# Three stages of a decoder kernel: the queue of a store, the engine of a rounding step, and where expert numbers are read into registers

### Which function is being tuned?

```python
# layer 0, feed-forward: top 4 of 16 experts
gate_up = jnp.einsum('th,ehd->etd', x, gate_up_proj) + gate_up_proj_bias[:, None, :]
gate, up = gate_up[..., ::2], gate_up[..., 1::2]
gate, up = jnp.minimum(gate, 7.0), jnp.clip(up, -7.0, 7.0)
glu = gate * jax.nn.sigmoid(gate * 1.702)
out = jnp.einsum('etd,edh->eth', (up + 1.0) * glu, down_proj) + down_proj_bias[:, None, :]

# layer 1, feed-forward: rounded activations, ternary weights, 704 hidden
def activation_quant(x):
    scale = 127.0 / jnp.clip(jnp.max(jnp.abs(x), axis=-1, keepdims=True), 1e-05, None)
    return jnp.clip(jnp.round(x * scale), -128, 127) / scale
hidden = jnp.square(jax.nn.relu(gate)) * up
return bitlinear(hidden, w_down)          # rounds hidden with activation_quant

# layers 2 and 3, keys and values
k_img = rms_norm(ctx_img @ Wk_img + bk_img, gk_img)
v_img = ctx_img @ Wv_img + bv_img
```

### Which lines change?

The store of the values moves from ScalarE's queue to SyncE's: for each item SyncE loads the context tile of four items on, waits until the values are laid out, stores them, and then stores the keys of two items back. In `phase_bit` the subtraction of the rounding constant moves from ScalarE to GpSimd, right behind the scaling. In `phase_experts0` both engines read expert numbers eight at a time, where the first of the eight is needed; the read ahead on TensorE is gone.

```diff
--- before.py
+++ after.py
@@ -1288,8 +1288,11 @@
 
     def sync(self, sp, step):
         for i in (2 * step, 2 * step + 1):
+            u = i % 2
             if i + 4 < self.ITEMS:
                 self.load(sp, i + 4)
+            sp.wait_ge(self.values_laid, i + 1)
+            sp.dma_start(self.vbd_dram[i // TILES][i % TILES], self.vbd[:, u, :]).then_inc(self.v_stored[u], 16)
             if i >= 2:
                 self.store_keys(sp, i - 2)
 
@@ -1298,6 +1301,7 @@
         self.store_keys(sp, self.ITEMS - 1)
         for u in range(2):
             sp.wait_ge(self.k_stored[u], 16 * (self.ITEMS // 2))
+            sp.wait_ge(self.v_stored[u], 16 * (self.ITEMS // 2))
 
     def gpsimd_setup(self, pool):
         pool.memset(self.vbd, 0.0).then_inc(self.made, 1)
@@ -1368,8 +1372,6 @@
             if u == 0:
                 square(i)
                 square(i + 1)
-            if i >= 1:
-                self.store_values(act, i - 1)
             if i >= 2:
                 act.wait_ge(self.v_stored[u], 16 * (i // 2))
             for b in range(2):
@@ -1378,16 +1380,6 @@
                     dst = self.vbd[SEQ * hh:SEQ * hh + SEQ, u, :].rearrange("p (b a h w) -> p b a h w", b=2, h=2, w=CV)
                     ins = act.activation(dst[:, b, :, hh, 0:CW], src, ACT.Copy)
             ins.then_inc(self.values_laid, 1)
-
-    def store_values(self, act, i):
-        u = i % 2
-        act.wait_ge(self.values_laid, i + 1)
-        act.dma_start(self.vbd_dram[i // TILES][i % TILES], self.vbd[:, u, :]).then_inc(self.v_stored[u], 16)
-
-    def scalar_end(self, act):
-        self.store_values(act, self.ITEMS - 1)
-        for u in range(2):
-            act.wait_ge(self.v_stored[u], 16 * (self.ITEMS // 2))
 
     def vector_setup(self, dve):
         dve.wait_ge(self.w_loaded, 16 * 12)
@@ -2244,6 +2236,10 @@
                         flat = h[:, t % 3, :, :].rearrange("p a c -> p (a c)")
                         pool.wait_ge(scaled, t + 1)
                         pool.tensor_scalar(flat, flat, col(scale, t), ROUND_MAGIC, ALU.mult, ALU.add).then_inc(h_scaled, 1)
+                        pool.wait_ge(h_scaled, t + 1)
+                        if t >= 2:
+                            pool.wait_ge(q_turned, t - 1)
+                        pool.tensor_scalar(q[:, t % 2, :], flat, ROUND_MAGIC, None, ALU.subtract).then_inc(quantised, 1)
 
             @block.tensor
             def _(pe):
@@ -2365,12 +2361,6 @@
                         act.wait_ge(quantised, t - 2)
                     act.activation(h[:, t % 3, :, :], rg[:, :, :], ACT.Square).then_inc(squared, 1)
 
-                def quantise(t):
-                    act.wait_ge(h_scaled, t + 1)
-                    if t >= 2:
-                        act.wait_ge(q_turned, t - 1)
-                    act.activation(q[:, t % 2, :], h[:, t % 3, :, :].rearrange("p a c -> p (a c)"), ACT.Copy, bias=-ROUND_MAGIC).then_inc(quantised, 1)
-
                 def copy_rows(t):
                     act.wait_ge(q_turned, t + 1)
                     if t >= 2:
@@ -2393,8 +2383,6 @@
                             copy_weights(i)
                     if ok(s - 1):
                         copy_rows(s - 1)
-                    if ok(s):
-                        quantise(s)
 
             @block.vector
             def _(dve):
@@ -3032,7 +3020,6 @@
                 act.activation(ex, ex, ACT.Exp).then_inc(exped, 1)
                 for j in range(STEPS):
                     keys.scalar(act, j)
-                keys.scalar_end(act)
 
             @block.vector
             def _(dve):
@@ -3463,6 +3450,7 @@
     nc = core.nc
     E, D2, D = weights.E, weights.D2, weights.D
     wgu, bgu, wd, bd = weights.wgu, weights.bgu, weights.wd, weights.bd
+    GROUP0 = 8
     n = "e0_"
     fetched = [core.sem(f"{n}f{u}") for u in range(2)]
     stored = [core.lasting_sem(f"{n}s{u}") for u in range(OUTS)]
@@ -3486,16 +3474,16 @@
         psA = ps(ctx, n + "psA", [P, 2, 512])
         psO = ps(ctx, n + "psO", [P, 2, 512])
 
-        def experts(engine, count):
+        def experts(engine):
 
             known = {}
 
             def of(t):
-                if t < T0 and t not in known:
+                if t not in known:
                     _, values = nc.values_load_multi_w_load_instructions(
-                        expert_of[0:1, t:min(t + count, T0)], engines=[engine], min_val=0, max_val=E - 1)
+                        expert_of[0:1, t:min(t + GROUP0, T0)], engines=[engine], min_val=0, max_val=E - 1)
                     known.update((t + i, value) for i, value in enumerate(values))
-                return known.get(t)
+                return known[t]
             return of
 
         with nc.Block() as block:
@@ -3521,7 +3509,7 @@
 
             @block.tensor
             def _(pe):
-                expert = experts(mybir.EngineType.PE, 4)
+                expert = experts(mybir.EngineType.PE)
                 pe.wait_ge(weights.up_loaded, 16 * (E + 1))
                 for s in range(-2, T0 + 2):
                     t, u = s + 2, s % 2
@@ -3541,7 +3529,6 @@
                         for k in range(KC):
                             ins = pe.matmul(psG[:, u, :], yT[:, u, k, :], wgu[:, e, k, :], start=(k == 0), stop=(k == KC - 1))
                         ins.then_inc(up_done, 1)
-                        expert(t + 1)
                     t, u = s - 1, (s - 1) % 2
                     if 0 <= t < T0:
                         pe.wait_ge(acted, t + 1)
@@ -3588,7 +3575,7 @@
 
             @block.vector
             def _(dve):
-                expert = experts(mybir.EngineType.DVE, 2)
+                expert = experts(mybir.EngineType.DVE)
                 dve.wait_ge(weights.up_loaded, 16 * (E + 1))
                 for s in range(-1, T0 + 2):
                     t, u = s, s % 2
```

### Where does the old version spend its time?

One profiled execution on the slowest core, in us unless ns is written; L12 is line 12 of the kernel. 1 busy time (PEld: TensorE's weight loads), 2 busy tenths in 40 slices (PEclk: granted clock), 3 DMA queues, 4 the chain that ended last, 5 costly groups with the idle time before them and its releaser, 6 DMA issues. The chain is left out here.

```text
span 3455.8 us, 60231 instructions
## 1 busy us (share of the span) xinstructions
PE 2828.4 (82%) x20178; PEld 1812.2 (52%) x20178; DVE 2143.7 (62%) x4920; ACT 1504.6 (44%) x3104; POOL 1038.2 (30%) x1438
## 2 busy tenths in 40 slices
PE   5488886667799995579947699999979949999995
PEld 4223333323455563433324487444448748888884
DVE  7789996677577776633459687788868840000003
ACT  5367774255233334679947554222225521222220
POOL 3211112377233335512266343000015651111110
PEclk7599998699899997579979899999989979999997
DMA  8866654499522333678600252000025421121214
GB/s 267 206 118 119 119 104 151 172 365 371 170 83 82 83 85 128 170 134 119 118 1 1 87 176 84 1 1 1 1 73 184 133 67 60 50 62 57 67 53 147
DMA packets 261550, 386.15 MB, mean 112 GB/s; under 512 B 56801, under 2 KB 188878, under 8 KB 260992
## 3 DMA queue, kind: packets, MB, share of 16 engines
q1 hardware_dynamic: 216848, 283.66, 31.4%
q0 software_dynamic: 25152, 68.22, 5.7%
q10 hardware_dynamic: 19248, 30.41, 2.4%
HBM read 227.49 MB, written 160.24 MB: 112 GB/s over the span
## 5 line engine op out<-in xcount | busy, mean ns | idle before, releaser
L3188 POOL DMA_INDIRECT rows_out<-e_out,e_tr_dest x224 | 234.8, 1048 | 816.9 <-DVE e_out L3788 478.8
L1102 ACT ACTIVATE a_pt<-a_psS 128x512 f32<-128x512 f32 x512 | 277.6, 595 | 107.7 <-PE a_psS L998 103.4
L3788 DVE COPY e_out<-e_psD 128x512 f32<-128x512 f32 x40 | 27.7, 691 | 461.6 <-PE e_psD L3756 461.4
L1124 DVE TENSOR_REDUCE a_mx_sb<-a_psM 128x4 f32<-128x1024 f32 x256 | 293.0, 1213 | 11.4 <-PE a_psM L981 10.4
L1012 PE MATMUL a_psV<-a_pt,a_vt 128*18 128x256 f32 x4096 | 293.6, 389 | 4.6 <-issue 4.1
L3686 ACT ACTIVATE e_hT<-e_psH 128x512 f32<-128x512 f32 x160 | 95.5, 597 | 445.3 <-PE e_psH L3745 445.3
L3745 PE MATMUL e_psH<-e_yT,e_w 128*128 128x256 f32 x1280 | 285.0, 381 | 1.6 <-issue 0.8
L3756 PE MATMUL e_psD<-e_w,e_hT 128*128 128x256 f32 x1280 | 282.7, 379 | 0.0
L3542 PE MATMUL e_psG<-e_wgu,e_yT 128*128 x576 | 275.2, 601 | 5.4 <-ACT e_yT L3575 4.2
L3745 PEld LDWEIGHTS e_psH<-e_yT,e_w 128*128 128x128 f32 x1280 | 244.5, 191 | 35.7 <-issue 2.1
L3756 PEld LDWEIGHTS e_psD<-e_w,e_hT 128*128 128x128 f32 x1280 | 240.3, 190 | 31.1
(11 more groups left out here) (434 smaller groups left out, 6137.6 us busy)
## 6 DMA issues: line engine op xcount, KB each, us to landing
kbd<-e_wd SPq DMA_DIRECT2D x64, 512.0 KB, 4.6
cr_kbd<-kbd SPq DMA_DIRECT2D x64, 512.0 KB, 3.5
rows_in<-zeros POOLq DMA_DIRECT2D x36, 522.0 KB, 6.6
e_xin<-rows_in SPq DMA_DIRECT2D x144, 128.0 KB
vbd<-e_bd ACTq DMA_DIRECT2D x64, 272.0 KB, 4.2
cr_vbd<-vbd SPq DMA_DIRECT2D x64, 272.0 KB, 2.8
cq_rows<-rows_out SPq DMA_DIRECT2D x32, 512.0 KB, 5.9
e_w<-in_L_ffn_w_dram SPq DMA_DIRECT2D x16, 1024.0 KB, 7.7
```

Source lines behind the costliest of these rows:

```text
L1102: act.activation(pt[:, probs(t, h), b, :, :], psS[:, unit(t, h, b) % S_BANKS, :].rearrange("p (k c) -> p k c", k=KC), ACT.Exp, scale=scale ...
L1124: dve.tensor_reduce(mx[:, t % 2, :, h, :], psM[:, k % 2, :, :].rearrange("p b (f c) -> p b f c", f=2), AX_X, ALU.max).then_inc(ring_read, 1)
L3188: pool.indirect_dma_start(out=self.rows_out[0:limit, :], out_offset=bass.IndirectOffsetOnAxis(ap=self.dest[:, t:t + 1], axis=0), in_=rows, ...
```

### How long did it take before?

| | |
|---|---|
| time, median of 3 (lowest, highest) | 3461.51 us (3457.57, 3461.85) |
| the profiled execution: time, span | 3457.57 us, 3455.8 us |
| TensorE busy | 2828.4 us (82%) |
| VectorE busy | 2143.7 us (62%) |
| ScalarE busy | 1504.6 us (44%) |
| GpSimd busy | 1038.2 us (30%) |
| DMA | 386.15 MB, mean 112 GB/s |

### What was predicted before the run?

Three stages, each with its own limit: TensorE for layer 0's experts, VectorE for the rounded layer, DMA engines for keys and values. +25 - 8 + 3 + 2 = +22 us gave 3484 us, range 3455 to 3514 us.

### Faster or slower?

Slower: a run takes 1.1% more time than it did.

| | before | after |
|---|---|---|
| median (lowest, highest) | 3459.54 us (3446.09, 3461.85) | 3494.45 us (3493.07, 3495.64) |
| ratio, 95% interval | | 1.0111 [1.0094, 1.013] |
| the profiled execution: time, span | 3457.57 us, 3455.8 us | 3507.26 us, 3505.5 us |

The change costs 35 us by these medians; the ratio, which takes in further executions, says 1.1%. The profiled execution of after is 12.8 us above its median; 9.2 us of that lie between the cross-attention of layer 3 and the experts of layer 3, where the kernels agree otherwise, and are left out of what follows.

A forecast was written before the change was run, and what follows sets the result against it.

The forecast's parts named there:

- Experts of layer 0: TensorE-bound stage: a read of eight takes about 2.9 us, 1.4 to 1.6 us open, 17 times: +25 us.
- nine search steps: Experts of layer 0: VectorE's reads no longer meet the destination search; about 0.9 us back in each of nine: -8 us.
- The rounded layer: `phase_bit`: GpSimd takes a 0.87 us operation 32 times into idle time, becomes nearly full, delays VectorE: +3 us.
- ScalarE's relief: `phase_bit`: VectorE is busy 131.8 of 150 us, so the 25 us ScalarE gives up are off the path.
- Keys and values: DMA engines 91% busy, no bytes move away; SyncE holds key stores back until values are laid: +2 us.
- The way to the other side: Experts' read of eight about 1.5 us, hidden; shorter search steps and earlier value stores leave 3450 us; chance of faster 0.18.

### Why was the forecast right in sign and range, and two of its terms too small?

The forecast was 3484 us, slower by 22 us; measured were 3494.45 us, slower by 35 us, inside the range of 3455 to 3514 us. It is inside because the range is wide: the largest cost came out right, but an equally large one was put at 3 us by a wrong mechanism.

**The main cause.** Two stages cost about the same. In the stage of the rounded layer the subtraction of the rounding constant, moved to GpSimd, takes 1.995 us a tile there and makes GpSimd the engine that sets the pace, 4.9 us a tile: the stage grows by 19.4 us, and by 19.0 us with this move alone (whole kernel 3482.4 us, ratio 1.0066). In the experts of layer 0 the read of eight expert numbers, no longer issued ahead, stops TensorE: the stage grows by 18.1 us, and by 15.7 us with the reads alone. The store of the values on SyncE's queue adds 8 us, 7 us alone. The three come to some 46 us in the profiled executions, and 35 us in the medians. Of the difference some 5 us lie between the experts of layer 0 and the rounded layer, where the profiled execution after the change took 460.3 us and that before 464.9 us; the other kernels, none of which changes anything there, took 458.5 to 465.0 us. The rest is open, and executions of one kernel differ by as much (3446 to 3467 us for the kernel before).

**Experts of layer 0: right in mechanism and size.** The forecast put a read of eight at some 2.9 us by the line through two shorter reads, about 1.5 us of it hidden, and so +25 us; measured are 2.98 us of idle time at the first read of eight on TensorE (1.58 us at the first of four before), and 17 steps longer by 26.6 us. It gave back 8 us in nine search steps, 0.9 us each; measured are 9.9 us in eight, 1.2 us each. Changing TensorE's reads alone, with VectorE reading two at a time, made the stage 42 us longer (498.9 us; the kernel 3502 us), so it is TensorE's read that costs, and VectorE's longer but rarer reads give back. The Trainium skill, page "DMA: Bandwidth & Descriptors", section "Latency and other measured facts", puts the floor of a register load (`tensor_load`) near 0.6 us and says the compiler unrolls it four times by default to spread it. The 0.94 us that VectorE stands for a read of two in the trace of before is above that floor.

**The rounded layer: the step that failed.** The forecast said that GpSimd takes over an operation "like its scaling, 0.87 us", becomes nearly full and delays VectorE by 3 us. The size of that operation was wrong: 1.995 us for the same 704 columns. With it the wait was wrong too: GpSimd does not merely delay VectorE, it sets the pace, and VectorE's last step waits 27.5 us for TensorE, which waits 27.4 us for GpSimd. Nor would 0.87 us have made GpSimd nearly full: 28 us on top of its 89 us are 117 of 150 us. Three rows of the kernel before hinted at it, one line apart in the code and over the same 1408 columns:

```profile
L2233 POOL TENSOR_SCALAR bp_wd<-bp_wd 128x1408 f32<-128x1408 f32 x1 | 5.0, 4958 | 0.1
...
L2234 POOL TENSOR_SCALAR bt_td<-bp_wd 128x1408 bf16<-128x1408 f32 x1 | 3.8, 3777 | 0.1
...
L2232 POOL TENSOR_SCALAR bp_wd<-bp_wd,bt_inv 128x1408 f32<-128x1408 f32 x1 | 1.4, 1433 | 0.1
```

Multiply and add (the last) takes 1.0 ns a column, subtract and minimum 3.5 ns, a maximum alone 2.7 ns. The moved operation is a lone subtraction. At the 2.7 ns of the lone maximum it comes to 1.9 us for 704 columns, an estimate; measured are 2.0 us. With 1.9 us in place of 0.87 us, GpSimd's work for a tile is 1.34 + 0.77 for an input, 0.87 for the scaling and 1.9, together 4.9 us, against some 4.1 us between tiles before, and the sum would have shown the new limit. Written as times 1.0 plus the negative constant, the operation took 0.778 us and the stage 143.4 instead of 150.8 us. That ScalarE's relief is worth nothing held: it was busy 82 us in the stage instead of 105 us, and the stage did not get shorter.

Even that faster form left 11.6 us. VectorE's scaling of the inputs grew from 0.509 to 0.700 us each, 6.2 us over the stage: it takes 0.34 us with nothing on GpSimd beside it, and 20 of 32 took 0.78 to 0.95 us, ending 0.15 us after an operation of GpSimd had ended (8 of 32 before). Another 4.6 us are VectorE's longer wait for TensorE ahead of its last step, whose cause is open. The Trainium skill, page "GPSIMD Engine Reference", section "Key points", says that GpSimd shares its SBUF interfaces with VectorE and contends with some of its modes; the growth of this operation's time beside GpSimd agrees with that, though no run here separates the port from other causes.

**Keys and values: right in kind, too small.** The forecast allowed 2 us because SyncE would hold stores of keys back. From item to item little or nothing is lost (184.0 us for the last 57 items against 184.1 us before, and 181.6 to 182.1 us in four more kernels with the store on ScalarE's queue). The cost is mostly an event at the start, where the values share SyncE's queue with a load of 4 MB that the forecast did not look at: with the store alone moved, ScalarE stood 10.7 us and VectorE 11.5 us for their buffers, and the first to seventh item took 30.4 instead of 23.1 us. Putting the load ahead of the first wait hardly helped (3465 us, ratio 1.0022; first to last item 213.3 us against 214.3 us): it gave back 4 us at the start and lost 3 us over the later items, for a reason that is open. So the late load is part of the cause and not the whole of it. The profile shows the DMA engines busy 100 to 103% from 700 us to the end of this stage, so what they lose at its start is not made up: between 652 and 658 us they moved 90 GB/s after the change and 274 GB/s before it.

```profile
652.00:658.00 6.00, 2.26 (x3) 1.18 (x4) 4.81 (x9) 2.17 (x9) 4.53 (x5) 0.50 0.26 90
...
682.00:688.00 6.00, 3.23 (x5) 1.03 (x4) 4.61 (x10) 2.69 (x11) 0.00 (x0) 0.78 0.76 270
```

These are windows of after; the last two columns are the DMA share and GB/s, and at 682 us the engines again run partly dry while the buffers are refilled.

**The way to the other side**, a read of eight of mostly fixed cost that takes 1.5 us and hides behind the projection down, did not come: the first read of eight took 2.98 us, and the pause of 1.5 us was there in all 17 steps.

### What carries over to other kernels?

Before moving an operation to another engine, look for a row of the same operation on that engine, not merely of the same shape: on GpSimd a lone subtraction took 2.8 ns a column and multiply-add 1.1 ns. A register read is hidden only while matmuls are queued ahead of it, so look at its place in the list and at its length: here a read of four behind the up projection was hidden wholly, and a read of eight behind the transposes, 2.98 us where least of it was hidden, left 1.5 us open. Place and length were changed together, and no run tells what each is worth. A small store moved to another queue must be checked against the largest transfer on that queue, even one that is issued once.

### What did the runs show of the hardware that was not expected?

- GpSimd's time for 704 columns depends on the pair of operations: 1.985 us for subtract alone, 0.778 us for multiply by 1.0 and add, both from f32 to bf16; the bf16 output is not what costs, since the scaling with f32 output took 0.859 us.
- VectorE's scaling of 256 f32 columns took 0.34 us alone and up to 0.95 us beside an operation of GpSimd. Before the change 8 of 32 took 0.78 us or more, and with the multiply-add of 0.778 us on GpSimd 20 of 32, and every one of these ended 0.15 us after an operation of GpSimd had ended. With the subtraction of 1.995 us there it was only 5 of 32.
- Reads of two numbers on VectorE beside reads of eight on TensorE were the worst mix: 498.9 us for the stage, against 472.5 us with eight on both and 456.8 us with TensorE reading four ahead.
- A 4 MB load held up the 272 KB stores issued behind it, whichever queue they were on: where the trace has the landing of the first two, it came 10.0 to 12.2 us after the issue on the other queue (five kernels), where ScalarE waited 6.6 to 7.9 us, and 14.1 us after it on the queue of the load, where ScalarE waited 8.9 us. The median over the stage before the change is 4.2 us.
